# An edge stage that keeps each block of gathered rows in a ring, and finds it by a table

## The chip, the cores and the metric

The kernel runs on one core of one Trainium2 chip. The metric is the time of the whole kernel on the device, in microseconds (us): the median of three runs.

## The reference

One graph attention layer (6,250 nodes of 256 values, 100,000 edges sorted by target, 8 heads) with its feed-forward net, and then a mixture of experts (8 experts, top 2). Cut to what matters here:

```python
xn = layer_norm(x)                                   # all nodes
h = (xn @ W).reshape(N, HEADS, HEAD_DIM)
a_src, a_dst = einsum(h, att_src), einsum(h, att_dst)
e = leaky_relu(a_src[src] + a_dst[dst], 0.2)         # one value per edge and head
ee = exp(e - segment_max(e, dst)[dst])
alpha = ee / segment_sum(ee, dst)[dst]
agg = segment_sum(h[src] * alpha[:, :, None], dst)   # gather, weigh, add up
out = layer_norm(agg + xn @ W_res + bias)
x1 = x + out + gelu_tanh(out @ ffn_w1 + ffn_b1) @ ffn_w2 + ffn_b2
y = x1 + top2_mixture_of_experts(x1)                 # gelu(xn @ W1[e]) @ W2[e]
```

## The kernel before, in words

There are four stages, one after the other: nodes, edges, layer, experts. The node stage writes for each node a row of 272 floats to `node_table` in HBM (264 of `h`, with a column of ones per head, and the 8 values `a_src`). The change is in the edge stage.

The edges are cut into 391 blocks of 256 edges (`NEB`), the nodes into 49 windows of 128 (`NT`). A step is one block against one window: a block whose targets cross from one window to the next has a step for each of them. That makes 439 steps, and 440 with the padding (`NSTEP`), in 55 groups of 8 (`NG`, `GS`). Step k of group g uses block `t` and window `w`, with `t + w` = 8g + k. A step has two tiles of 128 edges, so a group has 16 tiles (`GT`).

Each group goes through a chain in which every engine has a part. The order is written out by hand in `edges_pool`, `edges_act`, `edges_pe` and `edges_dve`: in iteration g, group g gets its scores, group n = g + 1 its one-hot matrices and running maxima, and group g - 1 is added up.

- POOL (`edges_pool`, L727) gathers the source rows: 16 indirect DMAs a group, each 128 rows of 272 floats, into one of four buffers `gath`. Group g waits at L721 until all sums of group g - 4 are made (`summed`).
- ACT builds the one-hot matrices (L809, L812), copies their transposes (L817), splits pieces of the expert weights on the side (L709), copies the gathered `a_src` of group n out in one copy (L825, `asrc`), and makes the exponentials (L840, `weights_ready`).
- PE transposes the one-hot matrices (L873), transposes `asrc` (L879), spreads node values to the edges with 48 small matmuls (L888, `edge_vals`), transposes the maxima (L894, `cand_turned`), makes a residual product in 49 of the groups (L787, L788), makes the maxima per node with 48 small matmuls (L907, `maxima_made`) and sums the weighed rows per node (L918, `summed`).
- DVE adds the sums to the window (L1006, L1010), scans the running maximum (L1021, L1023), makes the scores (L1031 to L1035, after `edge_vals`), and weighs the gathered rows in place (`messages`, L984): three operations of four tiles and four of one tile.

A register that an engine's addresses need is read from SBUF by `value_load`. Before, DVE does this once a group (L927).

## Time and profile before

| | us |
|---|---|
| median of 3 runs | 3387.96 |
| lowest and highest | 3384.88, 3390.82 |
| the profiled execution, its own time | 3385.38 |
| its span, first to last instruction | 3384.1 |

The profile and the trace are of one execution. Busy time over the span: PE 2113.1 us (62%), DVE 1652.9 (49%), ACT 1443.3 (43%), POOL 1194.3 (35%). The granted clock of TensorE is a share of its full speed: 1.00 is 2.4 GHz, 0.50 is 1.2 GHz. A row of a timeline has its start, its duration, the engine, the line of the kernel, the operation and what it writes and reads, how many it merges, and in brackets how long the engine was idle before it and what ended that. "remote" is an end of which the profile shows no instruction as the cause; "issue" is waiting for nothing that it shows.

### The profile page before, as it was taken

The numbers are of one execution on the slowest core, as the hardware profiler recorded it, in microseconds if no ns is written. First come the engines' busy times: TensorE is split into PE (matmuls) and PEld (weight loads), VectorE is DVE, ScalarE is ACT, GpSimd is POOL, SyncE is SP. The second block draws the span as 40 slices with busy tenths as digits, with TensorE's granted clock in tenths as the row PEclk, the third lists the DMA queues.
The fourth block names the chain that finished last, engine by engine and source line by source line (L and its number), as shares of the span: only waits on it lengthen the run. The fifth ranks groups of instructions, "written<-read, shape, count | busy, mean of one in ns | idle before, by whom it ended". The sixth has DMA issues, their size and how long they took to land.

```text
span 3384.1 us, 50990 instructions
## 1 busy us (share of the span) xinstructions
PE 2113.1 (62%) x16714; PEld 1810.0 (53%) x16714; DVE 1652.9 (49%) x5180; ACT 1443.3 (43%) x3212; POOL 1194.3 (35%) x1155
## 2 busy tenths in 40 slices
PE   4524445444544454445444553579998599999999
PEld 3313334333433343334333332468887599999999
DVE  5225445544544454445445544777776444444343
ACT  2323333323332333333333322446676456566565
POOL 2344433443344334433443344112334222222223
PEclk8656666666666666666666666689999799999999
DMA  5623332333333333333433343222222545442742
GB/s 157 168 84 103 110 98 83 107 107 99 91 99 106 98 91 111 104 89 91 114 104 94 85 112 97 92 74 76 90 68 74 182 139 144 140 143 46 239 144 39
DMA packets 212396, 363.03 MB, mean 107 GB/s; under 512 B 43798, under 2 KB 147568, under 8 KB 203300
## 3 DMA queue, kind: packets, MB, share of 16 engines
q0 software_dynamic: 63840, 151.61, 18.6%
q1 hardware_dynamic: 147716, 207.08, 18.4%
q8 instruction: 134, 2.20, 0.3%
q10 hardware_dynamic: 576, 1.09, 0.1%
q14 instruction: 130, 1.06, 0.1%
HBM read 431.90 MB, written 95.53 MB: 156 GB/s over the span
## 4 chain that ended last, share of the span: by engine, by line
PE 37%; another core or an unknown queue 30%; DVE 11%; issue 8%; ACT 6%; DMA 4%; SPq 2%; DVEq 1%; POOL 1%; ACTq 0%; POOLq 0%
PE bank L918 12%; PE bank L1094 6%; PE bank L1096 6%; PE bank L1095 6%; DMA expert_mem<-expert_rows 3%; PE bank L907 2%; DVE edge_mem L984 1%; ACT edge_mem L817 1%; DMA edge_mem<-in_x 1%; ACT layer_hid L1189 1%; DVE win_mem L1010 1%; DVE seg_max L1021 1%; ACT layer_mem L1188 1%; PE bank L504 1%
## 5 line engine op out<-in xcount | busy, mean ns | idle before, releaser
L727 POOL DMA_INDIRECT edge_mem<-node_table,src_col x880 | 837.4, 952 | 1187.7 <-PE bank L918 919.6
L918 PE MATMUL bank<-edge_mem 128*128 128x264 f32 x1760 | 550.4, 485 | 5.8 <-DVE edge_mem L984 3.3
L1094 PE MATMUL bank<-expert_rounded 128*128 128x256 f32 x1792 | 517.1, 289 | 0.0
L1095 PE MATMUL bank<-expert_rounded 128*128 128x256 f32 x1792 | 512.0, 286 | 0.0
L1096 PE MATMUL bank<-expert_rounded 128*128 128x256 f32 x1792 | 511.9, 286 | 0.0
L907 PE MATMUL bank<-cand,edge_mem 128*128 128x9 bf16 x2640 | 81.2, 169 | 647.3 <-DVE cand L1044 621.7
L918 PEld LDWEIGHTS bank<-edge_mem 128*128 128x128 f32 x1760 | 424.7, 247 | 110.0 <-issue 8.8
L1031 DVE TENSOR_TENSOR exponent<-edge_mem,bank 128x128 f32<-128x128 f32 x55 | 15.8, 288 | 929.3 <-remote 927.2
L833 ACT CAST cand<-bank 128x128 bf16<-128x128 f32 x55 | 14.8, 268 | 1019.9 <-remote 1005.9
L907 PEld LDWEIGHTS bank<-cand,edge_mem 128*128 128x128 bf16 x2640 | 75.5, 104 | 685.5 <-DVE cand L1044 659.0
L1791 POOL DMA_INDIRECT out<-expert_mem,slot_tok x112 | 189.6, 1693 | 549.9 <-DVE expert_mem L1729 459.0
L1094 PEld LDWEIGHTS bank<-expert_rounded 128*128 128x128 f32 x1792 | 349.5, 195 | 0.1
L1095 PEld LDWEIGHTS bank<-expert_rounded 128*128 128x128 f32 x1792 | 349.4, 195 | 0.0
L1096 PEld LDWEIGHTS bank<-expert_rounded 128*128 128x128 f32 x1792 | 348.9, 195 | 0.0
L1778 ACT ACTIVATE expert_mem<-bank,par 128x256 f32<-128x256 f32 x448 | 228.5, 510 | 268.1 <-PE bank L1096 268.0
L1090 DVE TENSOR_TENSOR expert_rounded<-expert_mem,expert_rounded 128x512 fp32r<-128x512 f32 x280 | 194.0, 693 | 282.7 <-ACT expert_rounded L1778 217.4
L984 DVE TENSOR_TENSOR edge_mem<-edge_mem,bank 128x1056 f32<-128x1056 f32 x385 | 294.4, 777 | 14.2 <-ACT bank L840 13.8
L809 ACT ACTIVATE edge_mem<-iota,dst_col 128x128 bf16<-128x128 bf16 x880 | 263.0, 388 | 4.9
L1778 ACT ACTIVATE expert_rounded<-bank,par 128x256 fp32r<-128x256 f32 x448 | 229.4, 512 | 0.0
L817 ACT COPY edge_mem<-bank 128x1024 bf16<-128x1024 bf16 x110 | 106.0, 1015 | 279.6 <-PE bank L873 225.6
L888 PE MATMUL bank<-parts,edge_mem 128*128 128x16 bf16 x2640 | 104.4, 171 | 155.0 <-issue 146.6
L1006 DVE TENSOR_TENSOR win_mem<-win_mem,bank 128x264 f32 x440 | 188.1, 428 | 16.7 <-issue 2.1
(230 smaller groups left out, 3999.3 us busy)
## 6 DMA issues: line engine op xcount, KB each, us to landing
expert_rounded<-split_w SPq DMA_DIRECT2D x224, 1024.0 KB
split_w<-piece_hi SPq DMA_DIRECT2D x72, 256.0 KB
split_w<-piece_lo SPq DMA_DIRECT2D x72, 256.0 KB
piece_full<-in_L_ffn_W SPq DMA_DIRECT2D x64, 256.0 KB
expert_mem<-expert_rows SPq DMA_DIRECT2D x56, 265.0 KB, 3.5
edge_mem<-node_table,src_col POOLq DMA_INDIRECT x880
node_table<-win_mem SPq DMA_DIRECT2D x12, 544.0 KB, 3.6
xn_in<-turned SPq DMA_DIRECT2D x49, 128.0 KB
```

Of the source, the lines that this page charges most:

```text
L727: pool.indirect_dma_start(gath[g % NGB][:, t, :], None, node_table, bass.IndirectOffsetOnAxis(ap=src_col[:, k, t % 2:t % 2 + 1], axis=0)). ...
L809: ins = act.activation(o16[:, t, :], iota16[:, :], ACT.Abs, scale=-1.0, bias=dst_col[:, k, t % 2:t % 2 + 1])
L907: ins = pe.matmul(b_ms[:, k * 9:(k + 1) * 9], o16[:, 2 * k + j, :], cand[:, i, j, k, :], start=(i == j == 0), stop=(j == 1 and i == 2))
L918: ins = pe.matmul(bank[5 + at % 3][:, 0:AGG], onehot[g % 2][:, 2 * k + j, :], gath[g % NGB][:, 2 * k + j, 0:AGG], start=(j == 0), stop=(j ...
L984: dve.tensor_tensor(rows_, rows_, wgt[:, r, :].unsqueeze(3).to_broadcast([P, end - first_, HEADS, HC]), ALU.mult).then_inc(weighted, 1)
L1006: t_scaled = step(dve.tensor_tensor(acc_h, acc_h, scale[:, k, :].unsqueeze(2).to_broadcast([P, HEADS, HC]), ALU.mult))
L1090: return eng.tensor_tensor(lo, full, hi.bitcast(F32), ALU.subtract)
L1094: pe.matmul(out_ap, s_hi, m_lo, start=start, stop=False)
L1095: pe.matmul(out_ap, s_lo, m_hi, start=False, stop=False)
L1096: return pe.matmul(out_ap, s_hi, m_hi, start=False, stop=stop)
L1778: ins = act.activation(d, bank[1 + m % 4][:, 0:SLOT], ACT.Gelu, bias=par[jf % 3][:, 2 * KC + m:2 * KC + m + 1])
L1791: pool.indirect_dma_start(out, bass.IndirectOffsetOnAxis(ap=slot_tok[:, js % NTB, t:t + 1], axis=0), yout[js % 3][:, t, :], None, compute_ ...
```

## The change

Each block is now gathered once, not once for each step that uses it: 782 indirect DMAs in place of 880. The rows go to a ring of 24 blocks (`ring`, 3 groups' worth of memory; the fourth buffer's memory becomes `weighed`, where the messages are written). POOL works in batches of 4 blocks (8 DMAs): before batch c (from the seventh on) it reads from the table `first_of` how many steps must be weighed until the places are free, and waits on `weighted` for that number. After the first two DMAs of a batch it waits until the batch before has landed and posts that on `landed`. ACT and DVE find the place of each step's block in the table `place_of`, by one `value_load` per step on each of the two, and ACT reads the table `need` for how many batches must have landed. ACT copies `a_src` step by step (8 copies), into two `asrc` buffers; DVE's scores read them from there. DVE's messages are 8 operations of two tiles, six at once and two in the loop that adds the sums. In the node stage `src` is loaded by blocks with plain DMAs in place of 4 indirect ones, and DVE computes the tables in 8 small operations. The loads for the layer stage wait on `weighted` and come in another order.

```diff
@@ -126,7 +126,13 @@
-        gath = [part(i * GT * ROW, GT, ROW) for i in range(NGB)]
+        RING, RB = 3 * GS, 4
+        NBT = -(-NEB // RB)
+        assert RING % RB == 0 and NEB % RING == RING * 0 + 7 and NGB == 4
+        ring_flat = part(0, RING * 2 * ROW)
+        ring = part(0, RING, 2, ROW)
+        weighed = part(3 * GT * ROW, GT, AGG)
@@ -148,6 +154,9 @@
+        place_of = sb1("place_of", [1, NSTEP], I32)
+        need = sb1("need", [1, NG], I32)
+        first_of = sb1("first_of", [1, NBT], I32)
@@ -176,7 +186,7 @@
-        asrc = sb1("asrc", [P, 2, GS, HEADS])
+        asrc = [sb1(f"asrc{i}", [P, 2, GS, HEADS]) for i in range(2)]
@@ -532,12 +544,17 @@
+        DIV_BY = 65536 // RING + 1
+        assert RB == 4 and all((b * DIV_BY) >> 16 == b // RING for b in range(NEB + 1))
...
+                for c in range(NK):
+                    b0 = min(c * P, NEB - P)
+                    sp.dma_start(rows_s[:, c, :].bitcast(I32), src_rows[b0:b0 + P, :]).then_inc(sources_loaded, 16)
@@ -556,13 +573,13 @@
+                pool.iota(place_of[:, :], pattern=[[1, NSTEP]], base=0, channel_multiplier=0).then_inc(pool_const, 1)
...
-                    pool.indirect_dma_start(rows_s[:, c, :].bitcast(I32), None, src_rows, at).then_inc(rows_gathered, 16)
@@ -593,6 +610,8 @@
+                dve.wait_ge(firsts_ready, 1)
+                dve.tensor_copy(first_of[:, :], first_w[0:1, 0:NEB:RB]).then_inc(firsts_kept, 1)
@@ -644,12 +664,32 @@
                     dve.wait_ge(cols_turned, 2 * NK * COLS.index(i) + q + 1)
-                    dve.tensor_copy(target[:, c * P:(c + 1) * P, j], bank[5 + q % 2][:, 0:P]).then_inc(cols_copied, 1)
+                    to, skip = slice(c * P, (c + 1) * P), 0
+                    if target is src_col and c == NK - 1:
+                        to, skip = slice(c * P, NEB), NK * P - NEB
+                    dve.tensor_copy(target[:, to, j], bank[5 + q % 2][:, skip:P]).then_inc(cols_copied, 1)
             if i == 9:
...
                 ins.then_inc(last_ready, 1)
+                block = place_of[:, :].rearrange("o (g k) -> o g k", k=GS)
+                tmp = step_tmp[0:1, :]
+                dve.wait_ge(pool_const, 10)
+                t = step(dve.tensor_tensor(place_of[:, :], place_of[:, :], win_row[:, :], ALU.subtract))
+                dve.wait_ge(dve_step, t)
+                t = step(dve.tensor_single_scalar(need[:, :], block[:, :, GS - 1], 2, ALU.arith_shift_right))
+                dve.wait_ge(dve_step, t)
+                step(dve.tensor_scalar(need[:, :], need[:, :], 1.0, None, ALU.add))
+                t = step(dve.tensor_scalar(place_of[:, :], place_of[:, :], 1.0, None, ALU.add))
+                dve.wait_ge(dve_step, t)
+                t = step(dve.tensor_scalar(tmp, place_of[:, :], float(DIV_BY), None, ALU.mult))
+                dve.wait_ge(dve_step, t)
+                t = step(dve.tensor_single_scalar(tmp, tmp, 16, ALU.arith_shift_right))
+                dve.wait_ge(dve_step, t)
+                t = step(dve.scalar_tensor_tensor(place_of[:, :], tmp, -float(RING), place_of[:, :], ALU.mult, ALU.add))
+                dve.wait_ge(dve_step, t)
+                dve.tensor_scalar(place_of[:, :], place_of[:, :], float(2 * ROW), None, ALU.mult).then_inc(places_known, 1)
@@ -660,13 +700,13 @@
-        QUART = GT // 4
-        LATE = [(3 * QUART + k, 3 * QUART + k + 1) for k in range(QUART)]
-        PIECES_M = [(0, QUART), (QUART, 2 * QUART), (2 * QUART, 3 * QUART)] + LATE
-        NM = len(PIECES_M)
-        def piece_of(t):
-            return next(m for m, (a, z) in enumerate(PIECES_M) if a <= t < z)
+        LATE = 2
+        def ring_place(eng, g, k):
+            return eng.value_load(place_of[0:1, g * GS + k:g * GS + k + 1], min_val=0, max_val=(RING - 1) * 2 * ROW)
+        def block_at(place_):
+            return ring_flat[:, bass.ds(place_, 2 * ROW)].rearrange("p (j c) -> p j c", c=ROW)
@@ -717,16 +757,28 @@
             pool.wait_ge(cols_copied, 2 * NK * 3)
-            for g in range(NG):
-                if g == 2:
+            pool.wait_ge(firsts_kept, 1)
+            def post(c):
+                tiles = 2 * min(RB, NEB - RB * c)
+                pool.wait_ge(gathered[c % NGB], 16 * (2 * RB * (c // NGB) + tiles))
+                pool.sem_inc(landed, 1)
+            for c in range(NBT):
+                if c == 3:
                     turned_all(pool)
-                if g >= NGB:
-                    pool.wait_ge(summed, GS * (g - NGB) + GS)
-                for t in range(GT):
-                    k = g * GS + t // 2
-                    pool.indirect_dma_start(
-                        gath[g % NGB][:, t, :], None, node_table,
-                        bass.IndirectOffsetOnAxis(ap=src_col[:, k, t % 2:t % 2 + 1], axis=0)).then_inc(gathered[g % NGB], 16)
+                if c >= RING // RB:
+                    pool.wait_ge(weighted, pool.value_load(first_of[0:1, c - RING // RB + 1:c - RING // RB + 2], min_val=1, max_val=NSTEP))
+                    pool.sem_inc(places_free, 1)
+                for b in range(RB * c, min(RB * (c + 1), NEB)):
+                    for j in range(2):
+                        pool.indirect_dma_start(
+                            ring[:, (b + 1) % RING, j, :], None, node_table,
+                            bass.IndirectOffsetOnAxis(ap=src_col[:, b, j:j + 1], axis=0)).then_inc(gathered[c % NGB], 16)
+                    if b == RB * c and c >= 1:
+                        post(c - 1)
+            post(NBT - 1)
@@ -818,11 +871,14 @@
-                    gb = gath[n % NGB].rearrange("p (k j) c -> p k j c", j=2)
-                    act.wait_ge(gathered[n % NGB], 16 * GT * (n // NGB + 1))
-                    if n >= 1:
-                        act.wait_ge(asrc_turned, n)
-                    act.copy(asrc[:, :, :, :], gb[:, :, :, AGG:ROW].rearrange("p k j h -> p j k h")).then_inc(asrc_ready, 1)
+                    places_ = [ring_place(act, n, k) for k in range(GS)]
+                    act.wait_ge(landed, act.value_load(need[0:1, n:n + 1], min_val=1, max_val=NBT))
+                    if n >= 2:
+                        act.wait_ge(asrc_turned, n - 1)
+                        act.wait_ge(scored, n - 1)
+                    for k in range(GS):
+                        ins = act.copy(asrc[n % 2][:, :, k, :], block_at(places_[k])[:, :, AGG:ROW])
+                    ins.then_inc(asrc_ready, 1)
@@ -835,7 +891,7 @@
-                        act.wait_ge(weighted, NM * g)
+                        act.wait_ge(weighted, GS * g)
@@ -876,7 +932,7 @@
-                        ins = pe.transpose(b_asrc[0:HEADS * GS, j * P:(j + 1) * P], asrc[:, j, :, :].rearrange("p k h -> p (k h)"), ident[:, :])
+                        ins = pe.transpose(b_asrc[0:HEADS * GS, j * P:(j + 1) * P], asrc[n % 2][:, j, :, :].rearrange("p k h -> p (k h)"), ident[:, :])
@@ -910,17 +966,17 @@
-            pe.wait_ge(weighted, NM * g + piece_of(2 * k + 1) + 1)
+            pe.wait_ge(weighted, at + 1)
...
-                ins = pe.matmul(bank[5 + at % 3][:, 0:AGG], onehot[g % 2][:, 2 * k + j, :], gath[g % NGB][:, 2 * k + j, 0:AGG],
+                ins = pe.matmul(bank[5 + at % 3][:, 0:AGG], onehot[g % 2][:, 2 * k + j, :], weighed[:, 2 * k + j, :],
...
-            words = {}
+            words, places_ = {}, {}
@@ -976,16 +1032,19 @@
-            def messages(g, m):
-                first_, end = PIECES_M[m]
-                r = slice(first_, end)
-                rows_ = gath[g % NGB][:, r, 0:AGG].rearrange("p t (h c) -> p t h c", c=HC)
+            def messages(g, k):
+                rows_ = block_at(places_[g][k])[:, :, 0:AGG].rearrange("p j (h c) -> p j h c", c=HC)
+                t = slice(2 * k, 2 * k + 2)
...
-                dve.tensor_tensor(rows_, rows_, wgt[:, r, :].unsqueeze(3).to_broadcast([P, end - first_, HEADS, HC]), ALU.mult).then_inc(weighted, 1)
+                if g >= 1:
+                    dve.wait_ge(summed, GS * (g - 1) + k + 1)
+                dve.tensor_tensor(weighed[:, t, :].rearrange("p j (h c) -> p j h c", c=HC), rows_,
+                                  wgt[:, t, :].unsqueeze(3).to_broadcast([P, 2, HEADS, HC]), ALU.mult).then_inc(weighted, 1)
...
+            dve.wait_ge(places_known, 1)
@@ -994,8 +1053,8 @@
-                        if k < QUART:
-                            messages(p, 3 + k)
+                        if k % 2 == 0 and k // 2 < LATE:
+                            messages(p, GS - LATE + k // 2)
@@ -1022,13 +1081,14 @@
-                    gb = gath[g % NGB]
+                    places_[g] = [ring_place(dve, g, k) for k in range(GS)]
...
-                    dve.wait_ge(gathered[g % NGB], 16 * GT * (g // NGB + 1))
+                    dve.wait_ge(asrc_ready, g + 1)
...
-                    t = step(dve.tensor_tensor(score[:, :, :], gb[:, :, AGG:ROW], ev[:, :, 0:HEADS], ALU.add))
+                    t = step(dve.tensor_tensor(score.rearrange("p (k j) h -> p k j h", j=2), asrc[g % 2][:, :, :, :].rearrange("p j k h -> p k j h"),
+                                               ev[:, :, 0:HEADS].rearrange("p (k j) h -> p k j h", j=2), ALU.add))
@@ -1038,13 +1098,14 @@
-                    messages(g, 0)
+                    for k in range(2):
+                        messages(g, k)
...
-                    messages(g, 1)
-                    messages(g, 2)
+                    for k in range(2, GS - LATE):
+                        messages(g, k)
@@ -1101,17 +1162,21 @@
             pieces_stored(sp, N_PIECES)
-            sp.wait_ge(summed, GS * (NG - 3))
-            for i, to in enumerate((fw1_hi, fw1_lo)):
-                sp.dma_start(to.rearrange("p a b -> p (a b)").bitcast(F32), split_w[E, 0, i, :, :]).then_inc(w1_loaded, 16)
-            sp.wait_ge(summed, GS * (NG - 2))
-            for i, to in enumerate((fw2_hi, fw2_lo)):
-                sp.dma_start(to.rearrange("p a b -> p (a b)").bitcast(F32), split_w[E, 1, i, :, :]).then_inc(w2_loaded, 16)
-            sp.wait_ge(summed, GS * (NG - 1))
+            def blocks_done(below):
+                sp.wait_ge(weighted, min(below + NT - 1, NSTEP))
+            blocks_done(NEB - 2 * GS)
             sp.dma_start(g2_row, ln2_g.unsqueeze(0).to_broadcast([P, D])).then_inc(layer_vectors, 16)
...
                 load_rows(b)
+            blocks_done(NEB - GS)
+            for i, to in enumerate((fw1_hi, fw1_lo)):
+                sp.dma_start(to.rearrange("p a b -> p (a b)").bitcast(F32), split_w[E, 0, i, :, :]).then_inc(w1_loaded, 16)
+            blocks_done(NEB + GS)
+            for i, to in enumerate((fw2_hi, fw2_lo)):
+                sp.dma_start(to.rearrange("p a b -> p (a b)").bitcast(F32), split_w[E, 1, i, :, :]).then_inc(w2_loaded, 16)
             sp.wait_ge(added, GS * NG)
```

The order of instructions on ACT in one group, from the copies of the transposes to the first copy that waits for PE again. Before (`L709` is a piece of the expert weights):

```order
L817 COPY edge_mem<-bank 128x1024 [waits oh_turned,edge_vals]
L817 COPY edge_mem<-bank 128x1024 [waits oh_turned]
L709 CAST piece_hi<-piece_full 128x512 [waits piece_low,piece_stored0,piece_loaded0]
L825 COPY asrc<-edge_mem 128x128 [waits asrc_turned,gathered3]
L830 CAST cand<-last_col 128x16 [waits maxima_made]
```

Now the same place, to the second of the eight copies. The pair `L706` stands eight times, once for each step:

```order
L870 COPY edge_mem<-bank 128x1024 [waits oh_turned,edge_vals]
L870 COPY edge_mem<-bank 128x1024 [waits oh_turned]
L749 CAST piece_hi<-piece_full 128x512 [waits piece_low,piece_stored1,piece_loaded1]
L706 TENSOR_LOAD place_of
L706 ISA x2
...
L875 TENSOR_LOAD need
L875 ISA x2
L880 ISA [waits scored,asrc_turned,landed]
L880 COPY asrc<-edge_mem 128x2x8
L880 ISA
L880 COPY asrc<-edge_mem 128x2x8
```

Nine register loads now stand between the transposes' copies and the copies of `a_src`, and seven copies are added.

On DVE, from the scan of the maxima to the first message of a group, before:

```order
L1021 SCALAR_TENSOR_TENSOR seg_max<-seg_new,bank 64x256 [waits cand_turned,seg_loaded1,asrc_turned]
L1023 TENSOR_TENSOR seg_max<-seg_max,seg_last 64x256 [waits scanned]
L1031 TENSOR_TENSOR exponent<-edge_mem,bank 128x128 [waits weights_ready,gathered2,edge_vals]
L1033 SCALAR_TENSOR_TENSOR exponent<-exponent 128x128 [waits dve_step]
```

and now (the pair `L706` stands eight times here too):

```order
L1080 SCALAR_TENSOR_TENSOR seg_max<-seg_new,bank 64x256 [waits cand_turned,seg_loaded0,asrc_turned]
L1082 TENSOR_TENSOR seg_max<-seg_max,seg_last 64x256 [waits scanned]
L706 TENSOR_LOAD place_of
L706 ISA x2
L706 TENSOR_LOAD place_of
L706 ISA x2
...
L1090 TENSOR_TENSOR exponent<-asrc,bank 128x128 [waits weights_ready,asrc_ready,edge_vals]
L1093 SCALAR_TENSOR_TENSOR exponent<-exponent 128x128 [waits dve_step]
```

Eight loads stand ahead of the scores; the scores wait for ACT's copies in place of the gathered rows.

On POOL, one batch. Before, a group was one waiting DMA and 15 more; now:

```order
L772 TENSOR_LOAD first_of
L772 ISA x2
L776 DMA edge_mem<-node_table,src_col 128x272 [waits weighted]
L776 DMA edge_mem<-node_table,src_col 128x272
L776 DMA edge_mem<-node_table,src_col 128x272 [waits gathered1]
L776 DMA edge_mem<-node_table,src_col 128x272 x5
```

The wait for PE's sums is gone; a wait for DVE's messages and one for the landing of the batch before have come.

## Rows read from the trace of the kernel before

**Rows 1.** Windows: length, busy PE, PEld, DVE, ACT, POOL, granted clock, DMA, GB/s
```profile
230.00:2152.00 1922.00, 929.03 (x7895) 700.33 (x7895) 929.22 (x3111) 648.51 (x1399) 776.58 (x816) 0.64 0.35 99
2152.00:2215.00 63.00, 43.43 (x429) 34.81 (x430) 55.67 (x183) 28.15 (x56) 0.00 (x0) 0.72 0.29 103
```
**Rows 2.** Waits of the whole execution: us, times, longest
```profile
DVE exponent L1031 <- remote: 927.2, 51, 18.6
```
**Rows 3.** The line L1031, whole execution
```profile
L1031 DVE TENSOR_TENSOR exponent<-edge_mem,bank x55: 271/288/289, 240.1 to 2209.4; 128x128 f32<-128x128 f32 x55
```
**Rows 4.** Timeline of POOL, one group's first and last gather
```profile
1006.84 0.94 POOL L727 DMA_INDIRECT edge_mem<-node_table,src_col  x1 [17.87 <-PE bank L918]
...
1025.77 0.94 POOL L727 DMA_INDIRECT edge_mem<-node_table,src_col  x1 [0.30 <-issue]
```
**Rows 5.** Timeline of DVE, the same stretch
```profile
1029.96 0.29 DVE L1031 TENSOR_TENSOR exponent<-edge_mem,bank 128x128 f32<-128x128 f32 x1 [18.05 <-remote]
```
**Rows 6.** Timeline of PE, the same stretch
```profile
1006.40 1.06 PE L873 MATMUL bank<-ident,edge_mem 128*128 128x128 bf16 x16
1010.32 0.41 PE L879 MATMUL bank<-ident,asrc 128*64 128x128 f32 x2 [2.86 <-ACT asrc L825]
1010.57 1.39 PE L888 MATMUL bank<-parts,edge_mem 128*128 128x16 bf16 x41
1012.51 0.24 PE L888 MATMUL bank<-parts,edge_mem 128*128 128x16 bf16 x3 [0.55 <-issue]
```
**Rows 7.** Timeline, the last gather of all, and DVE's scores after it
```profile
2148.72 0.95 POOL L727 DMA_INDIRECT edge_mem<-node_table,src_col  x1 [0.30 <-issue]
...
2171.74 0.29 DVE L1031 TENSOR_TENSOR exponent<-edge_mem,bank 128x128 f32<-128x128 f32 x1 [0.27 <-PE bank L888]
...
2190.61 0.29 DVE L1031 TENSOR_TENSOR exponent<-edge_mem,bank 128x128 f32<-128x128 f32 x1 [0.31 <-PE bank L888]
```
**Rows 8.** Timeline, the first burst: PE, then POOL's last of 64, then DVE
```profile
143.60 1.86 PE L873 MATMUL bank<-ident,edge_mem 128*128 128x128 bf16 x16 [7.38 <-issue]
165.10 0.63 PE L879 MATMUL bank<-ident,asrc 128*64 128x128 f32 x2 [19.64 <-issue]
166.96 0.47 PE L894 MATMUL bank<-ident,seg_max 64*128 64x64 f32 x2 [1.22 <-issue]
168.78 1.28 PE L907 MATMUL bank<-cand,edge_mem 128*128 128x9 bf16 x38 [1.35 <-issue]
172.69 0.17 PE L907 MATMUL bank<-cand,edge_mem 128*128 128x9 bf16 x1 [2.63 <-issue]
...
219.37 0.95 POOL L727 DMA_INDIRECT edge_mem<-node_table,src_col  x1 [0.30 <-issue]
...
230.25 0.17 DVE L937 TENSOR_SCALAR absent<-bank 128x8 f32<-128x8 f32 x1 [61.52 <-remote]
```
**Rows 9.** Line L927, DVE's register load: its three instructions, ns min/median/max
```profile
L927 DVEq TENSOR_LOAD <-win_word x55: 299/303/552, 168.4 to 2192.2; - x55
L927 DVEq FUSED_REGOPS  x55: 190/190/216, 169.0 to 2192.6; - x55
L927 DVEq SEQ_ASSERT  x55: 23/23/35, 169.3 to 2192.8; - x55
```
**Rows 10.** Timeline of ACT, a group after the last gather
```profile
2167.72 1.93 ACT L817 COPY edge_mem<-bank 128x1024 bf16<-128x1024 bf16 x2 [4.53 <-PE bank L873]
2169.53 0.31 ACT L825 COPY asrc<-edge_mem 128x128 f32<-128x128 f32 x1
```
**Rows 11.** Timeline of PE, a group after the last gather
```profile
2174.64 1.45 PE L907 MATMUL bank<-cand,edge_mem 128*128 128x9 bf16 x48 [2.67 <-DVE cand L1044]
```
**Rows 12.** Groups of instructions by form: the messages, and the pieces on ACT
```profile
L984 DVE TENSOR_TENSOR edge_mem<-edge_mem,bank 128x1056 f32<-128x1056 f32 x165 | 201.6, 1250 | 14.0 <-ACT bank L840 13.8
L984 DVE TENSOR_TENSOR edge_mem<-edge_mem,bank 128x264 f32<-128x264 f32 x220 | 92.9, 422 | 0.2 <-issue 0.2
...
L709 ACT CAST piece_hi<-piece_full 128x512 fp32r<-128x512 f32 x72 | 43.3, 631 | 15.4 <-DMA piece_full<-in_L_gnn_ffn_w 15.4
```

9 lines of the change are left out of this document (7 added, 2 removed).

## The prediction

> **What bounds the kernel now.** I read the windows of the edge stage first, then the waits, then one group in the timelines. Between 230 and 2152 us PE and DVE are busy 929 us each of 1922, ACT 649, POOL 777 [rows 1]: none is a bound by its work. The waits say where the time is: DVE's scores (L1031) wait 927 us in 51 groups for "remote" [rows 2]. L1031 opens 55 groups from 240.1 to 2209.4 us [rows 3]: 1969.3 us, 54 periods, 36.5 on average. I call its start T0.
>
> One period, T0 = 992.5 to 1029.96 (37.5 us): POOL stands until 1006.84, when PE's sums free a buffer, issues 16 gathers at about 1.25 us, the last at 1025.77 [rows 4]; DVE's scores start 3.2 us after its end [rows 5]. PE has the values for them at 1012.5 by its own records, about 6 us into the gathers [rows 6], yet DVE hears of it only at 1029.96. The last gather of all is at 2148.7; from then on a group takes 2190.61 - 2171.74 = 18.87 us (18.8 in the sums below) and the scores wait 0.3 us for PE [rows 7]. So the kernel can do a group in that time, and while POOL gathers PE's signals do not arrive: gathers and the others' work take turns.
>
> How much gets through first? In the burst of 64 gathers at the start, PE has 32 + 4 + 4 instructions (a matmul counts twice, with its weight load), whose signals come, and starts L907 at 168.8; after 76 instructions of L907 the next one starts 2.6 us late, and DVE hears of L907 only at 230.25, 61.5 us after its last work and after the gather at 219.4 [rows 8]. In a steady group, 32 + 4 + 96 = 132 instructions into the gathers, L888's signal did not get out [rows 6]. So the budget lies between 40 and 132 instructions counted from the start of a burst; the middle is 86, I take 80.
>
> **The change part by part.** *Fewer gathers:* 98 of 880, at 1.25 us [rows 4], 122 us of POOL. It is a gain only where POOL's gathering is on the path, which it is.
>
> *Register loads.* One load is 0.303 + 0.190 + 0.023 = 0.52 us, 0.6 us from its start to its third part's [rows 9]; I take 0.56, bounds 0.52 and 0.65. ACT has nine in a group, ahead of the copies of `a_src`: 5.0 us, of which the second copy of the transposes (0.95 us, rows 10 show both) and a piece (0.63, [rows 12]) cover at most 1.7, since the loads may run beside them [rows 10]. Seven more copies at 0.2 us (bounds: nothing, and 0.31 as the one at L825 [rows 10]) make 1.4. ACT: +4.7. DVE has eight where scan meets scores, 4.5 less 0.4 beside the scan: +4.1. The two stand in series, since PE turns `asrc` after ACT's copies, DVE scans after PE, and loads after its scan. A group without gathers becomes 18.8 + 4.7 + 4.1 = 27.6 us. The residual product is covered by DVE's loads now.
>
> The trace's load is 0.52 us. The Trainium skill ("DMA: Bandwidth & Descriptors", section "Latency and other measured facts") gives a `tensor_load` a floor of about 600 ns, twice the 303 ns shown here; by it the 17 loads would cost 5 us more a group, and the time would be about 3855. The measurement decides.
>
> *Where the gathers lie.* Before they started 14.4 us after T0, when PE's L907 (from T0 + 2.9 to 4.3 [rows 11]), 64 sums and nearly all else that frees the next group was done. Now a batch starts 0.2 us after the message that frees its places. Messages of two tiles cost, between 0.42 for one and 1.25 for four [rows 12], 0.70; messages 0 to 5 end at T0 + 2.1, 2.8, 3.7, 4.4, 5.1, 5.8, and 6 and 7 only after PE's L907. By the reference's `dst`, 92 batches are freed in 52 groups: 40 groups free two, 12 one. Thus the gathers start before or just behind L907 and sit upon PE's sums, which lie from T0 + 4.3 to 14.3 (64 instructions), with the transposes (32) to 15.3.
>
> A burst of two batches holds its signals 16 x 1.25 - 0.3 = 19.7, + 0.6 for POOL's load, + 0.75 for the wait for the landing (3.25 us after the last gather, two more gathers issued meanwhile), + 3.2 to the release = 24.3 us. One batch: 12.9. If the burst starts at s and signals got through up to point p of the chain, the period is s + burst + 27.6 - p:
>
> - first batch freed by message 3, 12 groups: s = 4.6; 80 instructions are the 64 sums and 16 transposes, p = 14.8; 28.9 + 12.8 = 41.7; 500 us.
> - by message 2, 7 groups: s = 3.9, L907 is not all done, p = 12.4; 43.4; 304 us.
> - by message 0 or 1, the second by 4 or 5, 13 groups: L907's 96 instructions exceed 80, p = 4.3 must be made up; 49.9 (8 groups) and 50.6 (5); 652 us.
> - by message 1 and 6, 8 groups: message 6 waits behind L907, so the second batch comes after the release, and it ends before ACT's loads do; 3.0 + 12.9 + 23.3 = 39.2; 314 us.
> - one batch, 12 groups: s = 5.3; 18.2 + 12.8 = 31.0; 372 us.
>
> The sum is 2142, + 27.6 and 20.5 for the last two = 2190, against 1969: **+221**. The first burst has 16 gathers fewer (48 for 64), -20 + 4 for the loads: -16. Node stage: eight small DVE operations against four indirect loads, +4. The layer's loads, moved: 0, because they start tens of microseconds before `added`; bounds -5 and +10. Together +209 on the profiled execution's 3385.4, which is 2.6 under the median: 3594, or 3597 by the median; I say **3595**.
>
> Bounds of this case: with a budget of 130, p is 15.3 in the first two kinds (0.5 x 12 + 2.9 x 7 = 26 us less) and 9.6 in the third (L907 and 34 of the sums' instructions; 5.3 x 13 = 69 us less): 3500; copies that cost nothing take off 1.4 x 52 = 73 more: 3427. A load of 0.65 us and copies at 0.31 add 17 x 0.09 + 0.8 = 2.3 us a group: 3715. Both ends together are unlikely: own range 3440 to 3700.
>
> **The rivals.**
>
> *The signals come through between batches (faster).* POOL now pauses some 1 us inside each batch and 0.6 us between batches, which it never did. For it: the release follows a pause. Against it: the release came 3.2 us after the last gather, and two gathers are still in flight in the new pause. If it happens, sums and transposes are through by the first batch's end, the chain runs beside the second up to L888, and some 5.5 us are left after the release: 28.9 + 5.5 = 34.4. 40 x 34.4 + 372 + 48 = 1796, -173; with -12: **3200**.
>
> *Loads hidden (faster).* If the stall stayed where it was, just ahead of T0, register loads would be done in it and the 122 us saved alone: **3263**. For it: the waits of up to 18.6 us [rows 2] are larger than the 8.8 us of loads and copies. Against: ACT's loads are behind the copies that need PE's transposes, and gathers no longer start there.
>
> *No turn-taking at all (faster).* The gathers may hold only the neighbour they have met so far. Then 54 x 27.6 = 1490, about **2900**. The 927 us of waits speak against it [rows 2]. The Trainium skill ("SBUF — State Buffer", section "Who interferes with whom") has DMA and compute engines on separate ports and "DMA never contends with a compute engine"; by it alone the gathers would not hold PE and this time would come out. The trace disagrees for the gathers of before.
>
> *Wholly serial (slower still).* If the budget is nearer 40, nothing behind L907 gets through in any group: burst 17.8 + 1.0 + 3.2 on average, + 27.6 - 4.3 = 45.3 us; 52 x 45.3 + 48 = 2404: about **3805**. It decides where the budget is under 64, the sums.
>
> *The change doesn't do what it says:* the gathers saved are sure (782 of 880); that gain and loss meet within 0.2% (7 us, about what a measurement of this kernel can tell from no change) needs 4 us less a group than I have.
>
> **How the numbers follow.** Forecast 0.58; signals between batches 0.20 (3200); loads hidden 0.06 (3263); no turn-taking 0.03 (2900); serial or dearer loads 0.08 (3805); a balance 0.05. Slower 0.58 + 0.08 = 0.66, faster 0.29, same 0.05. The range takes in the forecast's own and both faster cases around 3200, and leaves out 2900 and 3805: 3190 to 3700, 0.11 left out and something for the forecast's own tails. The likeliest case alone: 3440 to 3700.
>
> **What would show it.** Seventeen more register loads of 0.3 us in each group, nine on ACT before the `a_src` copies and eight on DVE before the scores; the pitch of the scores in two levels, near 31 in groups with one batch and 39 to 50 with two; POOL's bursts starting 2 to 5 us after T0, not 14; the "remote" wait moved from L1031 to the sums' additions (L1006's successor), the transposes' copies and DVE's wait for L907; periods of 27.6 after the last gather. The forecast is wrong if "remote" waits end inside a burst, between its batches; if the last groups, without gathers, take 19 to 22 us (loads hidden or cheap); or if L907's signal arrives in bursts that start before it (a budget over 96).

## The result, and the profile after

| | before | after |
|---|---|---|
| median of 8 runs, us | 3385.09 | 3541.10 |
| lowest and highest | 3379.93, 3390.82 | 3531.66, 3546.35 |
| span of the profiled execution | 3384.1 | 3543.7 |
| ratio, with its 95% interval | | 1.0457 [1.0443, 1.0471] |
| T0 of the first and of the last group | 240.09, 2209.41 | 223.96, 2359.99 |

The kernel is 4.6% slower, 156 us. The spans differ by 159.6 us: T0 of the first group comes 16.1 us earlier, the 54 periods take 2136.0 us for 1969.3 (+166.7), and from the last T0 to the end it is 1183.7 us for 1174.7 (+9.0). One run each of run 10 and of the kernel before beside it was slower at a lower granted clock (0.60 and 0.54, where the others have 0.77 and 0.75); the ratios leave both out.

Windows of the edge stage (length, busy PE, PEld, DVE, ACT, POOL, granted clock, DMA share, GB/s), beside [rows 1]:

```profile
230.00:2300.00 2070.00, 961.38 (x7882) 721.47 (x7880) 959.95 (x3175) 690.34 (x1762) 692.89 (x733) 0.63 0.29 86
```

All engines do nearly the work of before, ACT 42 us more and POOL 84 less, in 148 us more. The granted clock of the stage is the same, 0.63 for 0.64, so it is not the cause. The lines that answer to [rows 2, 3], from the waits of the execution and the line of the scores:

```profile
POOL edge_mem L776 <- DVE edge_mem L1041: 1181.7, 63, 29.6
...
ACT edge_mem L870 <- remote: 517.7, 35, 18.6
ACT edge_mem L870 <- PE bank L929: 351.5, 20, 24.4
...
DVE exponent L1090 <- issue: 257.8, 55, 5.0
...
DVE absent L993 <- remote: 206.5, 19, 34.8
...
DVE win_mem L1069 <- remote: 136.2, 44, 7.8
```

```profile
L1090 DVE TENSOR_TENSOR exponent<-asrc,bank x55: 286/289/290, 224.0 to 2360.0; 128x128 f32<-128x128 f32 x55
```

The stall (engines waiting for "remote" while POOL gathers) has left the scores. It now hits ACT's copies of the transposes (L870), the maxima (L993) and the added sums (L1069), so it cuts the chain in its middle. Ahead of the scores stand 4.7 us of register loads in each of 55 groups ("issue").

One group with two batches, the first freed by message 3 (T0 431.44 to 472.29, 40.9 us): timelines of PE, POOL, ACT and DVE.

```profile
434.51 1.45 PE L963 MATMUL bank<-cand,edge_mem 128*128 128x9 bf16 x48 [4.01 <-DVE cand L1105]
435.81 9.35 PE L974 MATMUL bank<-edge_mem 128*128 128x264 f32 x28
...
446.52 1.06 PE L929 MATMUL bank<-ident,edge_mem 128*128 128x128 bf16 x16
465.88 0.64 PE L935 MATMUL bank<-ident,asrc 128*64 128x128 f32 x2 [18.30 <-ACT asrc L880]
```
```profile
436.46 0.94 POOL L776 DMA_INDIRECT edge_mem<-node_table,src_col  x1 [20.67 <-DVE edge_mem L1041]
...
455.21 0.94 POOL L776 DMA_INDIRECT edge_mem<-node_table,src_col  x1 [0.30 <-issue]
```
```profile
459.24 1.93 ACT L870 COPY edge_mem<-bank 128x1024 bf16<-128x1024 bf16 x2 [17.26 <-remote]
461.05 0.63 ACT L749 CAST piece_hi<-piece_full 128x512 fp32r<-128x512 f32 x1
464.88 0.94 ACT L880 COPY asrc<-edge_mem 128x16 f32 x8 [3.20 <-issue]
```
```profile
466.55 0.68 DVE L1080 TENSOR_TENSOR_SCAN seg_max<-seg_new,bank 64x256 f32<-64x256 f32 x1 [4.14 <-PE bank L935]
...
472.29 0.29 DVE L1090 TENSOR_TENSOR exponent<-asrc,bank 128x128 f32<-128x128 f32 x1 [4.61 <-issue]
```

The burst starts at T0 + 5.0 and its last gather ends at 456.15. PE has turned the matrices by 447.6, but ACT hears of it only at 459.24, 3.1 us after the last gather. Then copies, ACT's loads (the 3.20), PE, the scan and DVE's loads (the 4.61) follow in series: 13.05 us. 5.0 + 19.7 + 3.1 + 13.05 = 40.85.

A group with batches freed by messages 0 and 4 (T0 544.16, period 47.7), PE, POOL and DVE:

```profile
547.23 1.44 PE L963 MATMUL bank<-cand,edge_mem 128*128 128x9 bf16 x47 [4.02 <-DVE cand L1105]
549.15 0.17 PE L963 MATMUL bank<-cand,edge_mem 128*128 128x9 bf16 x1 [0.49 <-issue]
549.18 5.43 PE L974 MATMUL bank<-edge_mem 128*128 128x264 f32 x12
```
```profile
547.14 0.94 POOL L776 DMA_INDIRECT edge_mem<-node_table,src_col  x1 [17.76 <-DVE edge_mem L1041]
...
565.88 0.94 POOL L776 DMA_INDIRECT edge_mem<-node_table,src_col  x1 [0.30 <-issue]
```
```profile
561.38 0.17 DVE L993 TENSOR_SCALAR absent<-bank 128x8 f32<-128x8 f32 x1 [11.76 <-remote]
...
569.88 0.43 DVE L1069 TENSOR_TENSOR win_mem<-win_mem,bank 128x264 f32 x1 [6.37 <-remote]
```

Here the burst catches L963: PE has made it by 549.32, but DVE hears of it at 561.38, after an idle time of 11.8 us and 5.4 us before the last gather ends. PE has made the first three steps' sums (the x12) by 554.6, and DVE hears of the first at 569.88, 3.1 us after the last gather.

A group with batches freed by messages 1 and 6 (T0 1016.81, period 40.5), where POOL itself pauses between its batches, DVE, POOL and ACT:

```profile
1029.16 0.94 POOL L776 DMA_INDIRECT edge_mem<-node_table,src_col  x1 [0.30 <-issue]
1030.36 0.17 DVE L993 TENSOR_SCALAR absent<-bank 128x8 f32<-128x8 f32 x1 [8.09 <-remote]
1032.71 0.94 POOL L776 DMA_INDIRECT edge_mem<-node_table,src_col  x1 [2.61 <-DVE edge_mem L1041]
...
1041.46 0.94 POOL L776 DMA_INDIRECT edge_mem<-node_table,src_col  x1 [0.30 <-issue]
1044.22 1.93 ACT L870 COPY edge_mem<-bank 128x1024 bf16<-128x1024 bf16 x2 [16.87 <-remote]
```

L963's signal comes 0.3 us after the first batch's last gather has ended, before the second batch begins; the turned matrices then wait for the end of the second.

The loads (beside [rows 9]), of ACT and DVE:

```profile
L706 ACTq TENSOR_LOAD <-place_of x440: 154/280/810, 163.4 to 2328.7; - x147
...
L706 DVEq TENSOR_LOAD <-place_of x440: 296/299/622, 218.8 to 2359.3; - x147
```

Without gathers (beside [rows 7]):

```profile
2309.91 0.29 DVE L1090 TENSOR_TENSOR exponent<-asrc,bank 128x128 f32<-128x128 f32 x1 [4.63 <-issue]
2337.31 0.29 DVE L1090 TENSOR_TENSOR exponent<-asrc,bank 128x128 f32<-128x128 f32 x1 [4.62 <-issue]
2359.99 0.29 DVE L1090 TENSOR_TENSOR exponent<-asrc,bank 128x128 f32<-128x128 f32 x1 [4.74 <-issue]
```

The last full group takes 27.4 us for 18.8.

### The profile page after: what moved, and what is told of

The parts are those of the page before. It is cut to its first block, busy times and chain, and to the rows that moved or that the text cites. A ratio compares the mean times of both kernels' runs of the same rounds, so it can differ in the third digit from the quotient of the medians.

```text
span 3543.7 us, 55926 instructions
## 1 busy us (share of the span) xinstructions
PE 2146.5 (61%) x16714; PEld 1831.5 (52%) x16714; DVE 1684.4 (48%) x5244; ACT 1484.2 (42%) x3597; POOL 1093.0 (31%) x1054
## 4 chain that ended last, share of the span: by engine, by line
PE 28%; another core or an unknown queue 19%; ACT 14%; issue 11%; DVE 8%; ACTq 7%; DVEq 7%; DMA 4%; SPq 2%; POOL 1%; POOLq 0%
PE bank L1155 6%; PE bank L1157 6%; PE bank L1156 6%; DVEq L706 6%; ACTq L706 6%; PE bank L974 5%; ACT edge_mem L862 4%; DMA expert_mem<-expert_rows 3%; ACT edge_mem L865 2%; ACT edge_mem L906 2%; ACT asrc L880 1%; DVE edge_mem L1041 1%; DVE seg_max L1080 1%; PE bank L935 1%
## 5 line engine op out<-in xcount | busy, mean ns | idle before, releaser
L776 POOL DMA_INDIRECT edge_mem<-node_table,src_col x782 | 739.3, 945 | 1428.7 <-DVE edge_mem L1041 1181.7
L974 PE MATMUL bank<-edge_mem 128*128 128x264 f32 x1760 | 602.2, 511 | 294.6 <-DVE win_mem L1069 188.4
L974 PEld LDWEIGHTS bank<-edge_mem 128*128 128x128 f32 x1760 | 440.4, 259 | 433.8 <-issue 329.2
L870 ACT COPY edge_mem<-bank 128x1024 bf16<-128x1024 bf16 x110 | 106.1, 1015 | 870.4 <-remote 517.7
L935 PE MATMUL bank<-ident,asrc 128*64 128x128 f32 x110 | 34.9, 421 | 639.5 <-ACT asrc L880 615.5
L935 PEld LDWEIGHTS bank<-ident,asrc 128*64 128x64 f32 x110 | 10.0, 140 | 649.9 <-ACT asrc L880 625.6
L1041 DVE TENSOR_TENSOR edge_mem<-edge_mem,bank 128x528 f32<-128x528 f32 x440 | 289.1, 699 | 21.9 <-ACT bank L896 19.8
L1069 DVE TENSOR_TENSOR win_mem<-win_mem,bank 128x264 f32 x440 | 188.3, 428 | 176.3 <-remote 136.2
L1065 DVE TENSOR_TENSOR win_mem<-win_mem,bank 128x264 f32 x440 | 187.9, 427 | 120.6 <-issue 101.8
L963 PE MATMUL bank<-cand,edge_mem 128*128 128x9 bf16 x2640 | 82.1, 169 | 263.3 <-DVE cand L1105 236.2
L963 PEld LDWEIGHTS bank<-cand,edge_mem 128*128 128x128 bf16 x2640 | 75.9, 104 | 298.8 <-DVE cand L1105 272.3
```

The source lines that it names most:

```text
L776: pool.indirect_dma_start(ring[:, (b + 1) % RING, j, :], None, node_table, bass.IndirectOffsetOnAxis(ap=src_col[:, b, j:j + 1], axis=0)).t ...
L974: ins = pe.matmul(bank[5 + at % 3][:, 0:AGG], onehot[g % 2][:, 2 * k + j, :], weighed[:, 2 * k + j, :], start=(j == 0), stop=(j == 1))
L1041: dve.tensor_tensor(weighed[:, t, :].rearrange("p j (h c) -> p j h c", c=HC), rows_, wgt[:, t, :].unsqueeze(3).to_broadcast([P, 2, HEADS, ...
L1069: dve.tensor_tensor(acc, acc, bank[5 + at % 3][:, 0:AGG], ALU.add).then_inc(added, 1)
```

## The experiments

Theory A is that of the prediction: while gathers are in flight PE's signals come late or not at all, so each group pays for the burst, less what lies under it, and the change moved the burst onto PE's sums and put 8 to 9 us of loads and copies in series. Its main rivals are B, that the position of the burst or of the loads does not matter, and C, that pauses in POOL's gathering let nothing through. Each ratio is to the kernel before on the same chip; it took 3387 us beside runs 1 and 3 to 9, and 3401 beside runs 2, 10 and 11. The sums of periods are of one execution each.

**1. All loads moved ahead.** ACT's nine loads go ahead of the wait for the turned matrices, DVE's eight ahead of the wait for the scan.

```diff
+                    places_ = [ring_place(act, n, k) for k in range(GS)]
+                    batches = act.value_load(need[0:1, n:n + 1], min_val=1, max_val=NBT)
                     for q in range(2):
                         act.wait_ge(oh_turned, 2 * n + q + 1)
...
+                if 0 <= g < NG:
+                    places_[g] = [ring_place(dve, g, k) for k in range(GS)]
                 if n < NG:
                     for i in pieces_of(n):
                         low_piece(i)
                     dve.wait_ge(asrc_turned, n + 1)
```

> The changed kernel with its register loads moved to where the engines stand idle anyway: ACT's nine ahead of the wait for the turned one-hot matrices, DVE's eight ahead of the wait for the scan. Theory A (17 loads in series on the chain, about 8 us a group; gathers sit on PE's sums): two-batch groups 8 us shorter (33 and 39), one-batch groups 7.6 shorter (about 23), the 8 groups with batches freed by messages 1 and 6 some 4.5 shorter, groups without gathers about 19.5: 3541 - 395 = about 3145. Rival B (the loads lie inside the stall, the loss is from where the gathers fall alone): within 30 us of 3541.

Measured: 3382.8 us, ratio 0.9989 [0.9975, 1.0003]; the 54 periods take 1968.8 us. That is 158 us less than after the change and equal to before: B falls, but A's 395 us were 2.5 times too many. The trace says why. DVE in the group without gathers that ends at 2173.43:

```profile
2172.37 0.68 DVE L1083 TENSOR_TENSOR_SCAN seg_max<-seg_new,bank 64x256 f32<-64x256 f32 x1 [4.75 <-issue]
...
2173.43 0.27 DVE L1092 TENSOR_TENSOR exponent<-asrc,bank 128x128 f32<-128x128 f32 x1
```

DVE's eight loads run from 2167.3 to 2172.2. They wait for no semaphore of their own, but the first starts only when the last arithmetic instruction ahead of them, which waits for one, has started (it ends at 2167.61); they now hold up the scan in place of the scores. Such a group takes 23.5 us, not 19.5. Besides, the residual product is no longer covered by DVE's loads, so L964 starts 3.7 us after T0 for 3.1, and in a two-batch group (T0 266.53) only 24 of the 32 matmuls of the sums get through before PE has to wait:

```profile
272.59 7.86 PE L975 MATMUL bank<-edge_mem 128*128 128x264 f32 x24 [0.93 <-issue]
283.57 1.64 PE L975 MATMUL bank<-edge_mem 128*128 128x264 f32 x4 [3.12 <-issue]
293.42 2.10 PE L975 MATMUL bank<-edge_mem 128*128 128x264 f32 x4 [8.21 <-issue]
```

**2. DVE's loads alone moved**, the second half of the edit above.

> The changed kernel with DVE's eight register loads alone moved ahead of the wait for the scan, where DVE idles while ACT does its own nine. Theory A1 (a load starts only when the engine's work before it is done; moving both sets, as in the first experiment, leaves DVE's 4.7 us in the open, so that either set can be hidden behind the other but not both): 4 us a group less the residual product's exposure, about 3380, as with both moved. Rival D (the shortfall of that experiment came from ACT's moved loads): about 3330 or below, 4 us a group and no more.

Measured: 3429.1 us, ratio 1.0096 [1.0076, 1.0115]; periods 2015.0 us. Neither number: 121 us of the periods come from DVE's loads, which now run beside ACT's, and only 46 more from moving ACT's too. That the two sets can hide behind each other holds; that nothing is left over for ACT's was wrong by these 46 us.

**3. Gathers after sums, first attempt.** Each batch waited for sums that PE had already made by T0.

```diff
+                    freeing = (FREED_BY[c - RING // RB + 1] - 1) // GS
+                    if freeing:
+                        pool.wait_ge(summed, GS * freeing)
```

> The changed kernel with each batch of gathers held back until PE has made the sums of the group before (the place where the gathers lay before the change; the step that frees a batch is written into the program for this dst). Theory A (while gathers run PE's signals do not arrive, so what matters is which work lies under the burst): the burst starts at T0 + 14.4, loads and copies run under it, 37.5 us for two batches, about 28 for one, 1886 us for the 54 periods in place of 2136: about 3290, below the kernel before. Rival B (the position does not matter, gathers and all else are simply in series): the burst is moved 10 us back and nothing is gained under it, about 8 us a group slower, 3900.

Measured: 3551.6 us, ratio 1.0481 [1.0449, 1.0514]; two-batch groups with message 3 take 41.4 us as after the change. The number waited for was one group too low, so nothing was held and the run tells only that a satisfied wait costs little (its interval overlaps that of the change). It tests neither theory.

**4. The same for the sums meant.**

```diff
+                    freeing = (FREED_BY[c - RING // RB + 1] - 1) // GS
+                    pool.wait_ge(summed, GS * (freeing + 1))
```

> The last attempt held batches back for sums that were made already; now for the sums of the group whose messages free the places, the ones that PE makes after T0. Theory A (what lies under the burst counts): the burst starts at T0 + 14.9 and the register loads, copies and spread values lie under it; two batches 38.6 us (37.5 of the kernel before and 1.1 for the residual product, as with the loads added there), one batch about 29, sum about 1940 in place of 2136: about 3345. Rival B (bursts in series with all else wherever they lie): 49 us for two batches, about 3850.

Measured: 3304.8 us, ratio 0.9761 [0.9745, 0.9777]; periods 1891.6 us. Nothing but the burst's place differs from the changed kernel, and it is worth 236 us. B is out. The size is 40 us better than expected, with groups between 29 and 43 us, since a batch held back may slip into the next group (some groups issue 8 gathers, others 22).

**5. Gathers after the maxima.**

```diff
+                    freeing = (FREED_BY[c - RING // RB + 1] - 1) // GS
+                    pool.wait_ge(maxima_made, min(freeing + 2, NG))
```

> The changed kernel with each batch held back until PE has made the maxima per node (L963) of the iteration (2 to 4 us later than now; the step that frees a batch is written into the program for this dst). Theory A (96 instructions of L963 inside a burst use up what gets through): the 13 groups of 47 us fall to about 42, the others stay within 1.5 us: about 3485. Rival B (a burst holds PE's signals for its whole length whatever was issued): the later start costs 2 us in 40 groups, 3560 to 3620.

Measured: 3486.3 us, ratio 1.0288 [1.0269, 1.0307]: A's number. The 13 groups that began their burst ahead of L963 fell from 47.0 to 41.8 us on average; the others stayed within 1.5 us on average. Whether L963 lies inside a burst is worth 5 us a group.

**6. The loads added to the kernel before**, in the same places, values unused.

```diff
+                    for k in range(GS + 1):
+                        act.value_load(win_word[0:1, n:n + 1], min_val=0, max_val=(1 << 27) - 1)
...
+                    for k in range(GS):
+                        dve.value_load(win_word[0:1, g:g + 1], min_val=0, max_val=(1 << 27) - 1)
```

> The kernel before with the change's 17 register loads a group added where the change has them (nine on ACT ahead of the copy of a_src, eight on DVE ahead of the scores), their values unused. Theory A: they lie under the gathers' burst, the period stays 37.5 us, and only the last three groups, without gathers, grow by 8 us: 3385 + 25 = 3410. Rival B (loads are in series with all else wherever they stand): 8.4 x 54 more, 3840.

Measured: 3472.2 us, ratio 1.0255 [1.0231, 1.0280], +85 where 25 and 455 were expected. Most of the 8 us a group hides under the late burst (38.6 us for 37.5), as A has it, and the two full groups without gathers grow from 18.9 to 26.9. What A missed is the 1.1 us in the others (and, outside the periods, a first T0 5.8 us later and 7.7 us behind the last). PE gets to its residual product only near the release, at T0 - 0.3, and ACT's copy of it (L794) then holds up the cast that the sums need (L852):

```profile
1056.97 1.86 PE L787 MATMUL bank<-Wres,xn_in 128*128 128x256 f32 x4 [0.44 <-issue]
...
1058.77 1.22 PE L788 MATMUL bank<-bias_row,ones 1*128 1x256 f32 x2
1060.02 0.37 ACT L794 COPY res_out<-bank 128x256 f32<-128x256 f32 x1 [1.21 <-PE bank L788]
1060.15 1.45 PE L909 MATMUL bank<-cand,edge_mem 128*128 128x9 bf16 x48 [0.16 <-DVE cand L1048]
1060.29 1.90 ACT L852 CAST edge_mem<-edge_mem 128x2048 f32<-128x2048 bf16 x1
...
1062.29 9.60 PE L920 MATMUL bank<-edge_mem 128*128 128x264 f32 x32 [0.70 <-issue]
```

The sums start 5.05 us after T0 (1057.24), in the kernel before 4.2.

**7. Two bursts for one.** The landing of a batch is waited for ahead of the next batch, not after its second gather.

```diff
+                if c >= 1:
+                    post(c - 1)
                 for b in range(RB * c, min(RB * (c + 1), NEB)):
...
-                    if b == RB * c and c >= 1:
-                        post(c - 1)
```

> The changed kernel, but POOL waits for the landing of the batch before ahead of the first gather of a batch, not after its second: two bursts of 10 us with a gap of 3 us for one of 20. Theory A (signals come out whenever all gathers have landed): first burst from T0 + 4.6 to its release at 17.5, the second to 30.4 with turned matrices, loads and copies under it; two-batch groups 31 to 35 us for 41 to 47, one-batch 30.4 as now: 3080 to 3200. Rival C (the gap is too short, signals stay held as long as POOL goes on): the gap is only lost, 3 us a group more, about 3670.

Measured: 3263.0 us, ratio 0.9622 [0.9594, 0.9649]; periods 1874.8 us. C is out: two lines moved are worth 278 us. POOL around a gap, and DVE's wait for L963 in the same group:

```profile
1016.89 0.94 POOL L778 DMA_INDIRECT edge_mem<-node_table,src_col  x1 [0.30 <-issue]
1020.46 0.95 POOL L778 DMA_INDIRECT edge_mem<-node_table,src_col  x1 [2.63 <-DMA edge_mem<-node_table,src_col]
```
```profile
1019.59 0.17 DVE L993 TENSOR_SCALAR absent<-bank 128x8 f32<-128x8 f32 x1 [9.05 <-remote]
```

L963's signal comes through in the gap, 1.8 us after the last gather's end. So it is in seven of the 21 groups with messages 0 or 1; in one it came at once, and in 13 it came 0.4 to 2.6 us before the eighth gather had ended, so for this signal the gap is not all that counts. For the turned matrices it is. In the group with message 3 at T0 944.85, the eighth gather, ACT and the ninth:

```profile
958.71 0.95 POOL L778 DMA_INDIRECT edge_mem<-node_table,src_col  x1 [0.30 <-issue]
961.60 1.93 ACT L870 COPY edge_mem<-bank 128x1024 bf16<-128x1024 bf16 x2 [6.21 <-PE bank L929]
962.26 0.94 POOL L778 DMA_INDIRECT edge_mem<-node_table,src_col  x1 [2.60 <-DMA edge_mem<-node_table,src_col]
```

ACT hears of them 16.8 us after T0, where it was 27.8 in the same group of the changed kernel, and its copies and loads run under the second burst. The 12 groups with message 3 fall from 41.4 to 32.0 us as expected. The 21 groups with messages 0 or 1 still take 40.3 on average (47.0 and 41.5 after the change), which I had not allowed for: their first burst still lies on L963, so the sums come under the second.

**8. Fewer loads.** Four places in one word: two loads for eight.

```diff
+        def ring_words(eng, g):
+            return [eng.value_load(place_word[0:1, 2 * g + i:2 * g + i + 1], min_val=0, max_val=(1 << 20) - 1) for i in range(2)]
...
+            place_ = (words_[k // 4] >> (5 * (k % 4))) & 31 if k % 4 else words_[k // 4] & 31
```

> The changed kernel with four places in one word: two loads a group for eight on DVE, three for nine on ACT, the place of a step by a shift and a mask in registers. Theory A (loads are in series on the chain, 0.56 us each): 12 fewer loads, -6.7 us, + 1 us for ACT's shifts between copies, and about 1 us because the residual product is no longer covered by DVE's loads: -4.7 us a group, about 3290, 3240 to 3340. Rival B (loads lie in the stall): within 30 us of 3541.

Measured: 3214.1 us, ratio 0.9497 [0.9479, 0.9514]; periods 1808.7 us, 6.1 us a group less, where 4.7 were expected, and the time lies below A's 3240 to 3340. The full group without gathers falls from 27.4 to 21.8. B falls again, and the ring with a cheap lookup is 173 us below the kernel before.

**9. Both together** (the edits of 7 and 8).

> Packed words and the wait for the landing ahead of each batch together. Theory A: what is saved on loads is hidden under the second burst in two-batch groups, so 31 us there and 24 to 25 in one-batch groups: 3000 to 3100, about 30 to 90 us below the kernel with the landing wait alone. Rival C (no signals in the gap): 3 us a group above the packed words alone.

Measured: 3057.0 us, ratio 0.9021 [0.9004, 0.9038]; periods 1672.8 us, 31.9 us for message 3, 34.1 for the 13 groups that free a batch by message 0 or 1 and another by 4 or 5, 25.1 with one batch. In the range for A, though 206 us below the landing wait alone and not 30 to 90. Where message 3 frees the first batch the saved loads had indeed been hidden under the second burst (32.0 us with the landing wait alone, 31.9 now). They had not been in the 21 groups with messages 0 or 1, where in nearly all the matrices are turned only under the second burst and the loads come after it (some 125 us less in all), nor in the 12 with one batch (62 us less). Windows of most of its edge stage:

```profile
210.00:1800.00 1590.00, 966.87 (x7749) 722.49 (x7750) 938.27 (x3087) 703.62 (x1734) 692.96 (x730) 0.66 0.39 111
```

The work of [rows 1] in 1590 us for 1922.

**10. Bursts also held until message 3**, so that none starts ahead of L963 (in the table, for any `dst`).

```diff
+                t = step(dve.tensor_scalar(first_of[:, :], first_of[:, :], float(GS), 4.0, ALU.mult, ALU.add))
+                dve.wait_ge(dve_step, t)
+                dve.tensor_tensor(first_of[:, :], first_of[:, :], first_w[0:1, 0:NEB:RB], ALU.max).then_inc(firsts_kept, 1)
```

> Packed words, the landing wait, and in the table of POOL's waits at least the fourth message of the group that frees a batch, so that no burst starts ahead of PE's L963. Theory A: the 13 groups that free a batch by message 0 or 1 and another by 5 fall from 34 us to about 32, the 8 with messages 1 and 6 from 35 to about 32; 3057 - 50 = about 3010, 2990 to 3060. Rival C (with the bursts split the place of L963 no longer matters, a later start costs up to 2 us): 3060 to 3100.

Measured: 3065.4 us, ratio 0.9023 [0.9003, 0.9042], the same as without the edit (0.9021), as C had it; A's gain of 50 us is not there. In its one profiled execution the 54 periods take 1649.3 us for 1672.8, and the 13 groups 32.3 for 34.1, which would speak for A, but that execution (3046.4) is the fastest of its kernel, and the one profiled in run 9 (3066.7) the slowest. Whether a small gain is left is not settled.

**11. The kernel before with its burst in halves.** No ring, no table.

```diff
+                    if t == GT // 2:
+                        pool.wait_ge(gathered[g % NGB], 16 * (GT * (g // NGB) + t))
```
(and the landing of the group before is waited for ahead of the first gather)

> The kernel before with its 16 gathers of a group in two halves: POOL waits until the first eight have landed before it issues the other eight. No ring, no table. Theory A (signals come out once all gathers have landed): the first half's release is 13 us after its start and frees the scores, the second half lies over L907 and the sums; 30 to 34 us a group for 37.5: 3100 to 3220. Rival C (the gap does nothing by itself): 3.2 us more a group, about 3550.

Measured: 3219.3 us, ratio 0.9472 [0.9455, 0.9489]; periods 1834.6 us, 34.0 on average over all 54, and from 29 to 41.5 in the groups with 12 gathers or more. At the upper end of A's range; C is out here too. The scores' wait falls from the 927.2 us of [rows 2] to this, in its waits, with others beside it:

```profile
DVE exponent L1035 <- remote: 406.8, 47, 13.0
ACT cand L837 <- remote: 362.1, 31, 16.0
DVE absent L941 <- remote: 273.5, 34, 11.0
```

## Why the prediction was right, and where not

The forecast was 3595, slower; measured 3541.1, inside the range and the likeliest case's own, with a loss of 156 us where 210 were forecast. The steps that came out cheaper than forecast make 78 us and those that came out dearer 29, so the total owes little to errors that cancel. By its steps (sums of periods, us):

| | forecast | measured |
|---|---|---|
| first T0, with the node stage | -12 | -16.1 |
| message 3, 12 groups | 500 | 496.9 |
| message 2, 7 | 304 | 282.7 |
| message 0 or 1, 13 | 652 | 611.1 |
| messages 1 and 6, 8 | 314 | 331.7 |
| one batch, 12 | 372 | 363.5 |
| last two periods | 48 | 50.1 |
| all 54 | 2190 | 2136.0 |

- *Gathers and signals.* Right: the burst starts 3 to 6 us after T0, and the stall moved to L870, L993 and L1069. Run 4 shows by itself that the place of the burst costs 236 us, run 5 that L963 inside it costs 5 us a group.
- *The budget of 80 instructions with nothing after it.* The mis-sized term. L963 after a burst that catches it was to be heard of only at the release; in the group shown it was at 561.38, 5.4 us before the last gather ended, and in all 13 groups it came before that end. The prediction had named this as a sign of being wrong, a signal of L907 that arrives in a burst that started before it, and another, a wait that ends between the batches of a burst; both were seen. L963's signal came 12.2 to 20.7 us after T0 in 20 of the 21 groups whose burst starts by message 0 or 1, and 5.4 to 5.7 in all others. The 21st, at 5.4, is one where POOL stood for 1.85 us after its first gather. So signals come late rather than never inside a burst. The 13 groups lost 41 us less than forecast. Message 2's groups, taken as losing part of the sums and the transposes, lost 21 less: ACT heard of the turned matrices 3.2 us after the last gather, as in those with message 3. A fixed count of 80 fitted where 80 instructions were what was needed; it is no rule here.
- *Messages 1 and 6.* 17.7 us dearer than forecast. The second batch was to end before ACT's loads do; it holds up the turned matrices, of which ACT hears at 1044.22, 1.8 us after the last gather, and 13 us of chain follow.
- *POOL's pauses inside a burst.* Forecast 1.35 us; not there. The pitch is 1.25 us from the first gather at 436.46 to the last at 455.21 (15 x 1.25 = 18.75), so neither the load nor the landing showed. Run 7 has POOL go on 2.6 us after the eighth gather, which two more gathers cover. The groups' start was 0.4 us later than taken, which gave part of it back.
- *Register loads.* DVE 4.6 us for 4.1; ACT's loads and copies 3.2 + 0.6 = 3.8 for 4.7; 27.4 us without gathers for 27.6. The Trainium skill's floor of 600 ns ("DMA: Bandwidth & Descriptors", section "Latency and other measured facts") would, as an estimate, have meant 5 us more a group. The trace disagrees: the loads took 0.28 and 0.30 us.
- *Node stage and layer.* The 4 us for the node stage are not to be seen in the first T0; behind the last T0 there are 9.0 us where I had 0, inside its bounds. Their causes are open.
- *Readings and sums.* [Rows 6] end before L888 does: its last matmul ends at 1014.82, 8 us into the gathers and not 6, so DVE still heard of it 15 us late. The period read there starts at 992.3, not 992.5. The sum of the wholly serial rival leaves out how late the burst starts, which the other sums count (3.9 us on average), so by its own steps it is some 200 us dearer than 3805. None of this moves the forecast. The last matmul of L888 in that stretch:

```profile
1014.65 0.17 PE L888 MATMUL bank<-parts,edge_mem 128*128 128x16 bf16 x1 [0.48 <-issue]
```

- *Rivals.* "Signals between batches" was wrong for most groups of this kernel, where POOL makes no pause in a burst (the release came 3.1 us after the last), but right as a mechanism: it shows in the groups with messages 1 and 6 (1030.36), and run 7 makes the pause in all and is 278 us faster. "Loads hidden" fell with runs 1 and 8, "no turn-taking" with run 4, "wholly serial" with the 496.9 and run 4.

Where did the expected gain go? The 98 gathers saved are worth 122 us of POOL's time, and each of two costs is more than that: the burst moved forward onto L963 and the sums (236 us between run 4 and the change), and the loads (327 us between run 8 and the change, for 12 of the 17). Each was measured by itself against the changed kernel; they can overlap, and no run has the later burst and the packed table together. With the burst cut in two and the packed table (run 9) the ring is 330 us below the kernel before; the gathers in two halves give 182 us without a ring.

## What to carry to other kernels

Before gathers are made fewer or earlier, look at which work lies under their burst: here the place of the burst was worth 236 us, and the 98 gathers saved 122. Look whether a burst can be cut where the producer waits for its landing. A lookup by registers cost half a microsecond a place here on each of two engines, in series with the engine's own work unless the engine stands idle there, so pack the table and unpack it in registers.

## What the runs showed of the hardware

- Gathers issued back to back delay what PE signals to other engines. In the changed kernel L963's signal came 7 to 15 us later than elsewhere in 20 groups (12.2 to 20.7 us after T0 for 5.4), and the sums' first signal at 569.88, with PE done before 554.6.
- Held signals come out soon after the last gather: ACT heard of the turned matrices 3.1 us after the last gather's end with message 3 (456.15 to 459.24), 1.8 with messages 1 and 6 (1042.40 to 1044.22), and 1.9 after the eighth where run 7 waits for the landing (959.66 to 961.60). Some come earlier, inside a burst. The path by which they are delayed is open; no run isolates it.
- A register load on DVE stands in line with its arithmetic: in run 1 the first of eight starts at 2167.3, with the last instruction ahead of it (which ends at 2167.61), and the eight keep DVE idle for 4.75 us.
- Copies of 128x16 on ACT overlap: eight take 0.94 us, so they start 0.11 us apart, though each takes 0.20.
